# A graph layer's group loop: six groups a turn, five of them with a TensorE chunk, and a weighing step in four column groups

## The chip, the cores and the metric

One core of one Trainium2 chip. The metric is the device time of one execution in microseconds (us). Engines are called by their short names: PE is TensorE, DVE is VectorE, ACT is ScalarE, POOL is GpSimd, SP is SyncE, which here only issues DMAs; a q behind a name (SPq, ACTq) is the engine's instruction queue issuing DMAs.

## The reference

12,500 nodes with 32 features, 200,000 edges sorted by destination, 86 relations. Per edge: a message through a relation-weighted sum of 16 basis matrices, and a scalar attention; per node: the sum of its edges' messages, plus a self-loop term of its last edge's source, relu, a residual and a layer norm. Cut to what matters:

```python
x = h[src]
y = h[dst]
c = w_comp[etype]
xb = jnp.einsum('ei,bio->ebo', x, weight)
msg = jnp.einsum('eb,ebo->eo', c, xb)
x_hat = x @ A1_w.T + A1_b
y_hat = y @ A2_w.T + A2_b + rel_emb[etype]
a = jnp.tanh(jax.nn.relu(jnp.sum(x_hat * y_hat, axis=-1) / scale))
nei = jax.ops.segment_sum(a[:, None] * msg, dst, num_segments=N)
...
curr = h[src[last_e]] @ self_loop_weight
h_new = jnp.where((in_deg > 0)[:, None], nei + curr, jnp.zeros_like(nei))
return jax.nn.relu(h_new)
...
x = _layernorm(x + _L0_gnn_ref(...), axis=-1)
```

## The kernel before

The edges are cut into 261 groups (`NG`) of six chunks (`FC`) of 128 edges; the last group has three chunks with edges. Every engine runs the same loop over groups in its own program order, and semaphores tie the engines together. Group g sits in slot `g % SLOTS` of an eight-slot ring (`SLOTS = 8`); a loop turn is eight groups, with the first eight groups written out ahead of the loop and the last thirteen behind it.

For one group:

- **Source rows.** POOL fetches the rows `x[src]` of a chunk with one indirect DMA (`gather`, line 566), 128 rows each, into `f_x`. The first 48 gathers (eight groups) are issued in the setup; a later group's gathers wait until the group eight places earlier has been scattered, and for its indices `f_src`. In the slots of `TAKEN` (six of eight) the sixth chunk is not gathered: PE sums it out of the whole node table with 30 bf16 matmuls against one-hot rows (`table_sum`, line 885), ACT makes the one-hots in two passes (`hot`, lines 732 and 734), DVE picks and folds the result into `f_x` (`pick`, line 1083, `choose`, line 1090). The 30 matmuls are cut into pieces over two groups (`TABLE_PIECES`), 22 or 23 of them in each group.
- **Destination and relation rows.** SP loads index rows and six windows of a table into a ring of `RS = 4` places (lines 474, 475, 496); DVE makes a one-hot (`one_hot`, line 1077, two groups ahead) and PE multiplies (`lookup`, line 844).
- **Score.** DVE multiplies and sums (`score`, lines 1098 and 1102), ACT takes tanh (line 697), DVE forms weights (line 1118) and spreads them over 16 bases and 21 nodes in two pieces (`spread`, line 1125).
- **Scatter.** PE multiplies `f_x` by the spread weights (line 859): 24 fp32 matmuls with 32 stationary columns, which go in turn to the four 32-row parts of the output. ACT copies the result to `f_z` (`copy_z`, line 705).
- **Weighing.** PE multiplies each of four parts of `f_z` (stationary, 126 columns) by the basis weights `wz` (32 columns moving), and a 32-row part by `ws`, all summed in one place (`weigh`, lines 866 and 867). ACT copies it (`copy_h`, line 712); PE places it in a window of 128 nodes (`place`, line 872); DVE adds it to the accumulator (`add_h`, line 1148).

PE's order in a group is scatter(g), place(g-2), lookup(g+2), weigh(g-1), table pieces. DVE's is score(g), weights, pick(g+1), add_h(g-4), choose(g+1), spread(g).

Before the loop, tables are built and stored to DRAM (line 490), SP and ACT load the first four places of the ring from it (lines 496 and 691), ACT copies the turned edge flags (line 674) into an array whose innermost index is the chunk, and ACT and DVE clear the accumulator (lines 684 and 1067); DVE waits for both clears ahead of its first one-hot. The parts of x for the table sums are split in the first two groups (`leave_x`, line 1132 on DVE, `split_x`, line 667 on ACT). After the loop the accumulator is turned, added to x and normalised.

Of the kernel before, what the change touches and what calls it, by code (L numbers as in the profile page):

```python
# [34 lines left out]
def build(nc, x, src, dst, etype, weight, w_comp, w_self, a1_w, a1_b, a2_w, a2_b, rel_emb, src_cols, chunk_bases, base_rows, out):  # L35
# [48 lines left out]
    ZBANK = 4  # L84
    SLOTS = 8
    RS = 4
# [17 lines left out]
    TAKEN = (0, 1, 2, 4, 5, 6)  # L104
# [3 lines left out]
    CYCLE = 4  # L108
    VR = 2
    HOTS = 2  # L110
    SUMS = 3
    TABLE_PIECES = (((LEAD, 0, 23),), ((LEAD - 1, 23, 30), (LEAD, 0, 15)), ((LEAD - 1, 15, 30), (LEAD, 0, 8)), ((LEAD - 1, 8, 30),))
# [20 lines left out]
    assert QROW <= P and SLOTS % 2 == 0 and HSPAN == 2 * NPART * TB and SLOTS <= ENDG <= 2 * SLOTS and NTAKEN % VR == 0 and NTAKEN % HOTS == 0 and NTAKEN % SUMS == 0 and SLOTS % CYCLE == 0 and all(k % CYCLE < 3 for k in TAKEN) and 4 * NTAKEN == 3 * SLOTS and 3 * HT == 30  # L133
    assert HCOL + GWIN <= 512 and HWCOL + D <= 512 and HW <= 512
    assert 2 * FC == 3 * ZBANK and 2 * LBANK * EPP <= 1024 and EP <= EPP
# [9 lines left out]
    with ExitStack() as ctx:  # L145
# [45 lines left out]
        f_edge = sb("f_edge", [P, 2, NCH], BF16)  # L191
        f_edge_turned = f_edge[:].rearrange("p s (q a) -> p s a q", a=CPP)
        f_last = f_edge[:, 0, :]
        f_loc = f_edge[:, 1, :]
# [16 lines left out]
        f_h = sb("f_h", [PLACES, D], F32)  # L211
        f_pl = sb("f_pl", [PLACES, 2, GWIN], F32)
# [68 lines left out]
        z_part = [((0, ZBANK), (ZBANK, FC)), ((0, FC - ZBANK), (FC - ZBANK, FC))]  # L281
# [3 lines left out]
        table_ps = [ps[b][:, 0:HW] for b in (3, 6, 7)]  # L285
# [67 lines left out]
        weighed = sem("weighed")  # L353
        h_copied = sem("h_copied")
# [71 lines left out]
        def z_at(k, c):  # L426

            flat = (k % 2) * FC + c
            return ps[flat // ZBANK], (flat % ZBANK) * ZC

# [21 lines left out]
        def _(sp):  # L452
# [39 lines left out]
            def load_q(g, k):  # L492
                _, base = nc.values_load_multi_w_load_instructions(bases[0:1, bass.ds(BROW * g, FC)], engines=[mybir.EngineType.SP],
                                                                   skip_runtime_bounds_check_because=IN_RANGE)
                for c in range(FC):
                    sp.dma_start(f_rhs[QP:KL, k, c].rearrange("n a c -> n (a c)"), q_dram[bass.ds(base[c], QW_ROWS), :]).then_inc(rows_loaded[k], 16)  # L496
# [4 lines left out]
            for k in range(0, RS, 2):  # L501
                load_q(k, k)
# [21 lines left out]
            with sp.Else():  # L524
# [4 lines left out]
                def turn(i, first, groups, last):  # L529
                    for k in range(first, groups):  # L530
# [4 lines left out]
                        load_q(g, k % RS)  # L535
# [244 lines left out]
        def _(pe):  # L780
# [66 lines left out]
            def scatter(g, k, peel):  # L847

                if not (peel and k < 1):
                    pe.wait_ge(z_copied, 2 * g)  # L850
# [451 lines left out]
```

## Time and profile before

| what | value |
|---|---|
| median of 3 runs | 1795.27 us (1794.06 to 1796.03) |
| profiled execution, its own time | 1797.86 us |
| its span in the trace | 1796.0 us |
| PE busy | 1663.0 us (93%) |
| PE weight loads busy | 1303.4 us (73%) |
| DVE busy | 1426.1 us (79%) |
| ACT busy | 828.1 us (46%) |
| POOL busy | 1329.6 us (74%) |

The span runs from the first to the last instruction in the trace; the profiled execution's own time is 1.9 us more. A busy share is a mean over setup, loop and end, which have different limits. Issuing a DMA is not counted as busy on SP and ACT, but POOL's gathers are, since POOL itself writes their descriptors.

### The profile page before, as it was taken

To read this page: it belongs to the slowest core of one execution; us is meant where nothing else is said; L and a number is where in the kernel's file an instruction comes from. 1 tells how busy PE (TensorE), PEld (TensorE's weight loads), DVE (VectorE), ACT (ScalarE), POOL (GpSimd) and SP (SyncE) were. 2 spreads that over 40 slices of the span, in tenths; PEclk is the share of its full clock that TensorE was granted. 3 is DMA by queue.
4 is the path that set the end of the run, shared out by engine and by line. 5 is a ranking of instruction groups with operands and counts; after the bars stand their busy time and mean duration, and the time that the engine had idled before them with its cause. 6 is when DMAs were issued, how large, how long until landed. Compare 5 with 4: busy or idle time off the path is not lost.

```text
span 1796.0 us, 74403 instructions
## 1 busy us (share of the span) xinstructions
PE 1663.0 (93%) x26166; PEld 1303.4 (73%) x26166; DVE 1426.1 (79%) x3104; ACT 828.1 (46%) x1487; POOL 1329.6 (74%) x1398
## 2 busy tenths in 40 slices
PE   3299999999999999999999999999999999999877
PEld 3277777777777777777777777777777777777666
DVE  7688888888887877777887788788778877878864
ACT  6654445544545444444544444444444444445311
POOL 7677777777777777777777777777777777777762
PEclk9599999999999999999999999999999999999955
DMA  8244444444444444444444444444344344444311
GB/s 203 62 100 99 95 93 95 94 97 93 96 89 87 96 89 87 90 87 90 90 96 88 83 92 89 90 89 92 84 88 97 89 86 90 88 89 90 77 31 37
DMA packets 235015, 161.61 MB, mean 90 GB/s; under 512 B 147253, under 2 KB 210693, under 8 KB 234801
## 3 DMA queue, kind: packets, MB, share of 16 engines
q1 hardware_dynamic: 161940, 76.27, 19.6%
q10 hardware_dynamic: 28970, 62.16, 13.1%
q0 software_dynamic: 44064, 22.65, 10.2%
q8 instruction: 24, 0.39, 0.1%
q14 instruction: 17, 0.14, 0.0%
HBM read 154.05 MB, written 6.77 MB: 90 GB/s over the span
## 4 chain that ended last, share of the span: by engine, by line
POOL 62%; issue 22%; PE 7%; SPq 2%; DVE 2%; DMA 2%; ACT 1%; POOLq 1%; ACTq 0%; DVEq 0%
POOL f_x L566 62%; PE ps L885 2%; PE ps L859 1%; PE ps L940 1%; SPq L496 1%; DMA xr<-in_x 1%; PE ps L866 1%; POOLq L595 1%; DVE q L1125 1%; PE ps L844 1%; ACT q L650 0%; ACT acc L684 0%; ACT f_edge L674 0%; PE ps L867 0%; ACTq L691 0%
## 5 line engine op out<-in xcount | busy, mean ns | idle before, releaser
L566 POOL DMA_INDIRECT f_x<-in_x,f_src x1377 | 1318.3, 957 | 426.9 <-issue 416.4
L885 PE MATMUL ps<-qf,qr 125*128 125x320 bf16 x3720 | 766.0, 299 | 0.0
L1125 DVE TENSOR_TENSOR q<-ps,f_sa 128x1344 f32<-128x1344 f32 (+1 forms) x522 | 605.9, 1202 | 8.2
L885 PE MATMUL ps<-qr 125*128 125x320 bf16 x1860 | 557.5, 300 | 0.0
L885 PEld LDWEIGHTS ps<-qf,qr 125*128 125x128 bf16 x3720 | 353.9, 98 | 132.3
L859 PE MATMUL ps<-q,f_x 128*32 128x84 f32 (+1 forms) x12528 | 356.2, 248 | 66.6 <-DVE q L1125 63.4
L859 PEld LDWEIGHTS ps<-q,f_x 128*32 128x32 f32 x12528 | 275.0, 111 | 156.0 <-DVE q L1125 86.5
L697 ACT ACTIVATE f_th<-f_sc 128x6 f32<-128x6 f32 x261 | 53.4, 204 | 667.7 <-DVE f_sc L1102 667.7
L732 ACT ACTIVATE qr<-q,iota_neg 125x1280 bf16<-125x1280 f16 x186 | 253.5, 1363 | 87.6 <-PE ps L885 50.0
L1098 DVE TENSOR_TENSOR f_prod<-ps,f_x 128x198 f32<-128x198 f32 x261 | 94.5, 362 | 238.1 <-DMA f_x<-in_x,f_src 125.7
L866 PE MATMUL ps<-wz,f_z 128*126 128x32 f32 x2088 | 280.7, 279 | 0.0
L866 PEld LDWEIGHTS ps<-wz,f_z 128*126 128x126 f32 x2088 | 257.7, 195 | 1.1 <-issue 1.1
L734 ACT ACTIVATE qr<-qr,ones 125x1280 bf16<-125x1280 bf16 x186 | 253.4, 1362 | 6.1
L885 PEld LDWEIGHTS ps<-qr 125*128 125x128 bf16 x1860 | 181.7, 98 | 71.0
L705 ACT COPY f_z<-ps 128x420 f32<-128x420 f32 (+1 forms) x522 | 193.8, 425 | 70.1 <-PE ps L859 64.5
L844 PEld LDWEIGHTS ps<-f_rhs,f_oh 128*128 128x128 bf16 x4698 | 140.8, 97 | 73.2 <-issue 73.2
L844 PE MATMUL ps<-f_rhs,f_oh 128*128 128x49 bf16 x4698 | 169.3, 186 | 20.5 <-DVE f_oh L1077 20.5
L1090 DVE TENSOR_REDUCE f_x<-f_sel 128x32 f32<-128x320 f32 x186 | 132.1, 710 | 5.9
L1077 DVE TENSOR_SCALAR f_oh<-f_rows,iota_p 128x768 bf16<-128x768 bf16 x261 | 113.1, 434 | 20.7 <-issue 14.1
L1083 DVE SCALAR_TENSOR_TENSOR f_sel<-iota_r,f_hcol,ps 128x320 f32<-128x320 f32 x186 | 100.4, 540 | 13.3 <-PE ps L885 13.3
L867 PE MATMUL ps<-ws,f_z 32*126 32x32 f32 x522 | 106.4, 284 | 0.0
L1118 DVE SCALAR_TENSOR_TENSOR f_sa<-f_th,f_s 128x126 f32<-128x126 f32 x261 | 73.8, 283 | 39.6 <-ACT f_th L697 29.4
(124 smaller groups left out, 894.6 us busy)
## 6 DMA issues: line engine op xcount, KB each, us to landing
q<-source_places ACTq DMA_DIRECT2D x186, 320.0 KB
f_rows<-edge_relation SPq DMA_DIRECT2D x261, 144.0 KB
f_rhs<-q_table SPq DMA_DIRECT2D x1554, 9.2 KB
f_x<-in_x,f_src POOLq DMA_INDIRECT x1377
f_rows<-edge_window_row SPq DMA_DIRECT2D x261, 48.0 KB
f_src<-in_src_cols SPq DMA_DIRECT2D x254, 3.0 KB, 2.0
q_table<-q SPq DMA_DIRECT2D x5, 643.1 KB
out<-qr SPq DMA_DIRECT2D x5, 280.0 KB
```

Of the source, the lines that this page charges most:

```text
L566: return nc.gpsimd.indirect_dma_start(into, None, table, bass.IndirectOffsetOnAxis(ap=index, axis=0))
L705: nc.scalar.copy(f_z[:, k % 2, :, lo:hi, :].rearrange("p b c n -> p c b n"), bank[:, at:at + (hi - lo) * ZC].rearrange("p (c b n) -> p c b ...
L732: nc.scalar.activation(f_hot[:, o % HOTS, :], f_vr[0:NPART, o % VR, :], ACT.Square, bias=iota_neg[0:NPART, 0:1]).then_inc(hot_squared, 1)
L734: nc.scalar.activation(f_hot[:, o % HOTS, :], f_hot[:, o % HOTS, :], ACT.Relu, bias=ones[0:NPART, 0:1], scale=-1.0).then_inc(hot_ready, 1)
L844: last = nc.tensor.matmul(vq_ps[k % 2][:, c, :], f_oh[:, k % 2, c * P:(c + 1) * P], f_rhs[:, k % RS, c, a, :], start=(a == 0), stop=(a == 2))
L859: last = nc.tensor.matmul(bank[j * D:(j + 1) * D, at + lo:at + ZC], f_x[:, k % SLOTS, c, 0:D], fw2[:, k % 2, c, j * JB * WIN + lo:(j + 1) ...
L866: nc.tensor.matmul(hw_ps[k % 2], f_z[:, k % 2, 1 + b].rearrange("p c n -> p (c n)"), wz[:, b, :], start=(b == 0), stop=False)
L867: nc.tensor.matmul(hw_ps[k % 2], f_z[0:D, k % 2, 0].rearrange("p c n -> p (c n)"), ws[:], start=False, stop=True).then_inc(weighed, 1)
L885: last = nc.tensor.matmul(table_ps[o % SUMS], f_hot[:, o % HOTS, t * P:(t + 1) * P], x3[a][:, t * HW:(t + 1) * HW], start=(n == 0), stop=( ...
L1077: nc.vector.tensor_scalar(f_oh[:, k % 2, :], f_rows[:, k % RS, :], iota_p[0:KL, 0:1], None, ALU.is_equal).then_inc(onehots, 1)
L1090: nc.vector.tensor_reduce(f_x[:, k % SLOTS, FC - 1, 0:D], f_sel[:].rearrange("p h d -> p d h"), AX_X, ALU.add).then_inc(chosen, 1)
L1125: nc.vector.tensor_tensor(f_w[:, k % 2, lo:hi, 1:NB + 1, :], vq_ps[k % 2][:, lo:hi, 0:NB].rearrange("p c (b o) -> p c b o", o=1).broadcast ...
```

## The change

- The ring has six slots and the loop turn six groups; five of six groups have a chunk summed by PE (`TAKEN`), in place of six of eight. The ring of table rows has three places. PE's tables are cut into 27 matmuls in five groups and 15 in one, and they stand in two parts (`TABLES_EARLY`, `TABLES_LATE`).
- Weighing is turned round: `wz` (32 columns) is stationary, `f_z` (126 columns) moves, and the four products go to the four 32-row parts of one bank; `ws` is added to the first. ACT copies that to `f_ht`, and one matmul with a stack of four identities (`stack`) sums the four parts (`sum_weighed`). It stands between the two parts of the tables.
- The scattered sums lie three chunks to a bank instead of four, so a group has two banks for itself, and scatter waits for the copies of the group before last instead of the last.
- DVE picks and folds the coming group's chunk ahead of the score instead of in the middle of the weights.
- The edge flags are stored as they come out of the turn (chunk index outside); readers take a strided column.
- Two DMAs from a zero tile clear the accumulator; DVE's wait for it moves to the first `add_h`. SP and ACT share the first loads of places 0 and 1; SP loads place 2. The split of x starts ahead of the first group.

```diff
-    ZBANK = 4
-    SLOTS = 8
-    RS = 4
+    ZBANK = 3
+    SLOTS = 6
+    RS = 3
...
-    TAKEN = (0, 1, 2, 4, 5, 6)
+    TAKEN = (0, 1, 2, 3, 4)
...
-    TABLE_PIECES = (((LEAD, 0, 23),), ((LEAD - 1, 23, 30), (LEAD, 0, 15)), ((LEAD - 1, 15, 30), (LEAD, 0, 8)), ((LEAD - 1, 8, 30),))
+    TABLES_EARLY = (((LEAD, 0, 12),), ((LEAD - 1, 15, 30),), ((LEAD - 1, 12, 28),), ((LEAD - 1, 9, 25),), ((LEAD - 1, 6, 22),), ((LEAD - 1, 3, 19),))
+    TABLES_LATE = (((LEAD, 12, 15),), ((LEAD, 0, 12),), ((LEAD - 1, 28, 30), (LEAD, 0, 9)), ((LEAD - 1, 25, 30), (LEAD, 0, 6)),
+                   ((LEAD - 1, 22, 30), (LEAD, 0, 3)), ((LEAD - 1, 19, 30),))
...
-            for k in range(0, RS, 2):
-                load_q(k, k)
+            for k in range(RS):
+                load_q(k, k, HC if k < RS - 1 else FC)
...
+            sp.dma_start(accT[:, 0:clear].rearrange("d (r c) -> d r c", c=2 * UW),
+                         zero[HP:HP + D, :].rearrange("d (o c) -> d o c", o=1).broadcast_to([D, clear // (2 * UW), 2 * UW])).then_inc(acc_clear, 16)
...
-                nc.scalar.copy(f_edge_turned[:, :, n * LBANK:n * LBANK + width, :], turned_ps[n][:, :, 0:width, 0:EP]).then_inc(last_copied, 1)
+                nc.scalar.copy(f_edge[:, :, n * LBANK:n * LBANK + width, :], turned_ps[n][:, :, 0:width, 0:EP]).then_inc(last_copied, 1)
...
-            for lo, hi in ((EW + 1, 3 * EW + 1), (4 * EW + 1, ROWS)):
-                nc.scalar.activation(accT[:, lo:hi], zero[HP:HP + D, 0:1].broadcast_to([D, hi - lo]), ACT.Copy).then_inc(acc_clear, 1)
...
+            def copy_ht(g, k, first):
+                act.wait_ge(weighed, g + 1)
+                if not first:
+                    act.wait_ge(hw_summed, g)
+                nc.scalar.copy(f_ht[:], hwt_ps[k % 2]).then_inc(ht_copied, 1)
...
                         tanh(g, k)
+                        if not (peel and k < 2):
+                            copy_ht(g - 2, k - 2, peel and k == 2)
...
-                if not (peel and k < 1):
-                    pe.wait_ge(z_copied, 2 * g)
                 if not (peel and k < 2):
+                    pe.wait_ge(z_copied, 2 * g - 2)
...
-                    nc.tensor.matmul(hw_ps[k % 2], f_z[:, k % 2, 1 + b].rearrange("p c n -> p (c n)"), wz[:, b, :], start=(b == 0), stop=False)
-                nc.tensor.matmul(hw_ps[k % 2], f_z[0:D, k % 2, 0].rearrange("p c n -> p (c n)"), ws[:], start=False, stop=True).then_inc(weighed, 1)
+                    nc.tensor.matmul(hwt_ps[k % 2][b * D:(b + 1) * D, :], wz[:, b, :], f_z[:, k % 2, 1 + b].rearrange("p c n -> p (c n)"), start=True, stop=(b > 0))
+                nc.tensor.matmul(hwt_ps[k % 2][0:D, :], ws[:], f_z[0:D, k % 2, 0].rearrange("p c n -> p (c n)"), start=False, stop=True).then_inc(weighed, 1)
+
+            def sum_weighed(g, k):
+                pe.wait_ge(ht_copied, g + 1)
+                nc.tensor.matmul(hw_ps[k % 2], f_ht[:], stack[:], start=True, stop=True).then_inc(hw_summed, 1)
...
-            dve.wait_ge(acc_clear, 4)
```

On PE, inside one group of the loop, from the place step to the middle of the tables, before (`wz,f_z` and `ws,f_z` are the weighing, `qf,qr` and `qr` the tables; 126x32 is 126 stationary columns by 32 moving):

```order
L872 MATMUL ps<-f_pl,f_h 32x128
L840 REGISTER_ALU
L844 MATMUL ps<-f_rhs,f_oh 128x49 x18
L866 MATMUL ps<-wz,f_z 126x32 x4
L867 MATMUL ps<-ws,f_z 126x32
```

The same stretch now, with the last rows of the early tables, the summing matmul (`stack,f_ht`) and the first of the late tables:

```order
L895 MATMUL ps<-f_pl,f_h 32x128
L860 REGISTER_ALU
L861 ISA
L864 MATMUL ps<-f_rhs,f_oh 128x49 x18
L885 MATMUL ps<-f_z,wz 32x126 x4
L886 MATMUL ps<-f_z,ws 32x126
...
L908 MATMUL ps<-qf,qr 128x320 x2
L908 MATMUL ps<-qr 128x320
L908 MATMUL ps<-qf,qr 128x320
L890 MATMUL ps<-stack,f_ht 126x32
L908 MATMUL ps<-qf,qr 128x320
```

The five weighing matmuls have changed their stationary side, and a sixth, which depends on a copy by ACT, stands in the middle of the tables.

On DVE, from the last step of the setup to the first group's score, before (`f_off<-f_offi` is the last of the index work, `acc` the accumulator, `f_oh` the one-hots):

```order
L1065 SCALAR_TENSOR_TENSOR f_off<-f_offi,place_n,f_off 126x261
L1067 MEMSET acc 32x2305
L1067 MEMSET acc 32x2304
...
L1077 TENSOR_SCALAR f_oh<-f_rows,iota_p 128x768 x2
L1105 TENSOR_TENSOR f_s<-f_edge,iota_r 128x126
L1098 TENSOR_TENSOR f_prod<-ps,f_x 128x198
L1077 TENSOR_SCALAR f_oh<-f_rows,iota_p 128x768
```

And now:

```order
L1096 SCALAR_TENSOR_TENSOR f_off<-f_offi,place_n,f_off 126x261
...
L1166 TENSOR_TENSOR qr<-xr,qf 125x1600
L1166 TENSOR_TENSOR q<-xr,qf 125x1600
L1105 TENSOR_SCALAR f_oh<-f_rows,iota_p 128x768 x2
L1138 TENSOR_TENSOR f_s<-f_edge,iota_r 128x126
L1126 TENSOR_TENSOR f_prod<-ps,f_x 128x198
L1105 TENSOR_SCALAR f_oh<-f_rows,iota_p 128x768
```

The two clears are gone from DVE, and the first two pieces of the split of x stand ahead of the first one-hot.

## Rows read from the trace of the kernel before

**Rows 1.** The page: busy tenths of each engine in 40 slices.
```profile
PE   3299999999999999999999999999999999999877
...
POOL 7677777777777777777777777777777777777762
```

**Rows 2.** The page: the chain that ended last, shares by engine.
```profile
POOL 62%; issue 22%; PE 7%; SPq 2%; DVE 2%; DMA 2%; ACT 1%; POOLq 1%; ACTq 0%; DVEq 0%
```

**Rows 3.** Stretches: start:end, length, then busy us by engine, clock, DMA.
```profile
200.00:300.00 100.00, 100.00 (x1617) 78.59 (x1618) 85.20 (x186) 50.16 (x90) 75.92 (x80) 1.00 0.48 96
1300.00:1400.00 100.00, 96.39 (x1522) 74.67 (x1522) 80.05 (x178) 47.68 (x87) 75.67 (x80) 1.00 0.40 88
```

**Rows 4.** Waits from 300 to 1600 us: total us, times, longest.
```profile
DVE f_prod L1098 <- DMA f_x<-in_x,f_src: 102.2, 58, 2.7
...
POOL f_x L566 <- PE ps L859: 0.3, 1, 0.3
```

**Rows 5.** Timeline of POOL: start us, us, what, idle before.
```profile
76.72 1.82 POOL L566 DMA_INDIRECT f_x<-in_x,f_src  x1 [5.83 <-PE ps L859]
...
92.09 0.94 POOL L566 DMA_INDIRECT f_x<-in_x,f_src  x1 [0.91 <-PE ps L859]
...
1745.98 0.95 POOL L566 DMA_INDIRECT f_x<-in_x,f_src  x1 [0.30 <-issue]
```

**Rows 6.** Timeline of PE, one group at full load.
```profile
203.05 0.43 PE L885 MATMUL ps<-qf,qr 125*128 125x320 bf16 x2
203.41 1.10 PE L859 MATMUL ps<-q,f_x 128*32 128x105 f32 x46
...
205.13 1.04 PE L866 MATMUL ps<-wz,f_z 128*126 128x32 f32 x8
206.44 0.31 PE L885 MATMUL ps<-qr 125*128 125x320 bf16 x1
...
209.53 1.10 PE L859 MATMUL ps<-q,f_x 128*32 128x105 f32 x46
```

**Rows 7.** Timeline of DVE at the loop's start.
```profile
68.77 0.75 DVE L1077 TENSOR_SCALAR f_oh<-f_rows,iota_p 128x768 bf16<-128x768 bf16 x2 [14.13 <-issue]
...
70.52 0.56 DVE L1077 TENSOR_SCALAR f_oh<-f_rows,iota_p 128x768 bf16<-128x768 bf16 x1
...
71.93 2.32 DVE L1125 TENSOR_TENSOR q<-ps,f_sa 128x1344 f32<-128x1344 f32 x2
74.17 1.81 DVE L1132 TENSOR_TENSOR qr<-xr,qf 125x1600 f32<-125x1600 f32 x1
```

**Rows 8.** Timeline of ACT in the setup.
```profile
43.61 11.32 ACT L674 COPY f_edge<-ps 128x870 bf16<-128x870 bf16 x3
...
57.27 3.12 ACT L680 COPY f_rhs<-rel 96x3528 bf16<-96x3528 bf16 x1
...
60.42 6.98 ACT L684 ACTIVATE acc<-zero 32x4608 f32<-32x4608 f32 x2
```

**Rows 9.** Timeline of SP's queue, in the setup and in one group.
```profile
34.51 11.05 SPq L490 DMA_DIRECT2D q_table<-q  x10
51.38 7.86 SPq L496 DMA_DIRECT2D f_rhs<-q_table  x12
...
1207.94 0.35 SPq L527 DMA_DIRECT2D f_src<-in_src_cols  x1
...
1210.34 3.00 SPq L496 DMA_DIRECT2D f_rhs<-q_table  x6
```

**Rows 10.** The page: DMA issues, KB each, us to landing.
```profile
f_src<-in_src_cols SPq DMA_DIRECT2D x254, 3.0 KB, 2.0
q_table<-q SPq DMA_DIRECT2D x5, 643.1 KB
```

**Rows 11.** The page: a group of instructions; busy us, mean ns of one, idle before.
```profile
L859 PE MATMUL ps<-q,f_x 128*32 128x84 f32 (+1 forms) x12528 | 356.2, 248 | 66.6 <-DVE q L1125 63.4
```

**Rows 12.** Timeline of PE: the last group's scatter.
```profile
1753.25 1.93 PE L859 MATMUL ps<-q,f_x 128*32 128x105 f32 x46 [0.32 <-issue]
```

More of the change, by code:

```diff
@@ L746, in _ @@
             with act.Else():
+                for n in range(SPIECE):
+                    split_x(n, 1)
                 def turn(i, groups, peel, end):
@@ L754, in turn @@
                             copy_h(g - 2, k - 2, peel and k == 2)
+                        if peel and k == 1:
+                            for n in range(SPIECE):
+                                split_x(n, 2)
                         if taken(i, k + LEAD + 1, peel, end) is not None:
@@ L758, in turn @@
                             hot(i, k + LEAD, peel, end)
-                        if peel and 1 <= k <= 2:
-                            for n in range(SPIECE):
-                                split_x(n, k)
                 turn(0, SLOTS, True, False)
@@ L854, in scatter @@
                     pe.wait_ge(w_ready, 2 * g + h + 1)
-                    for c in range(*z_part[k % 2][h]):
+                    for c in range(*z_part[h]):
                         bank, at = z_at(k, c)
@@ L880, in table_sum @@
                         pe.wait_ge(x_split, 3 * SPIECE)
-                    if not (peel and o < SUMS):
-                        pe.wait_ge(picked, m - SUMS + 1)
+                    if not (peel and o < HOTS):
+                        pe.wait_ge(picked, hot_before(m, o) + 1)
                 for n in range(first, end):
                     t, a = n // 3, n % 3
-                    last = nc.tensor.matmul(table_ps[o % SUMS], f_hot[:, o % HOTS, t * P:(t + 1) * P], x3[a][:, t * HW:(t + 1) * HW],
+                    last = nc.tensor.matmul(table_ps[o % HOTS], f_hot[:, o % HOTS, t * P:(t + 1) * P], x3[a][:, t * HW:(t + 1) * HW],
                                             start=(n == 0), stop=(n == 3 * HT - 1))
@@ L920, in turn @@
                             weigh(g - 1, k - 1)
-                        for ahead, first, stop in TABLE_PIECES[k % CYCLE]:
+                        for ahead, first, stop in TABLES_EARLY[(k + LEAD) % CYCLE]:
+                            if taken(i, k + ahead, peel, end) is not None:
+                                table_sum(i, k + ahead, peel, first, stop)
+                        if not (peel and k < 1):
+                            sum_weighed(g - 1, k - 1)
+                        for ahead, first, stop in TABLES_LATE[(k + LEAD) % CYCLE]:
                             if taken(i, k + ahead, peel, end) is not None:
@@ L924, in _ @@
                 pe.wait_ge(rel_spread, 1)
+                pe.wait_ge(stacked, 1)
                 lookup(0, 0, 0)
@@ L1145, in add_h @@
                 dve.wait_ge(placed, g + 1)
-                if not first:
+                if first:
+                    dve.wait_ge(acc_clear, 32)
+                else:
                     dve.wait_ge(h_added, g)
@@ L1221, in _ @@
                 dve.wait_ge(place_made, 2)
+                for n in range(SPIECE):
+                    leave_x(n, 0)
                 for k in range(2):
```

95 lines of the change are left out of this document (53 added, 42 removed).

## The prediction, made before the change was run

> **What bounds the kernel now.** I read the busy slices first. PE shows nine tenths nearly everywhere and POOL seven, so PE looks like the bound [rows 1]. The chain that ended last says otherwise: 62% of the span is POOL's gathers and 22% "issue", which here is the step between two gathers [rows 2]. The stretches settle it: at 200 to 300 us PE has no idle time at all, at 1300 to 1400 us it idles 3.6 us in 100, while POOL's busy time is the same 75.7 to 75.9 us in both, all the room that its fixed step between gathers leaves [rows 3]. So there are two phases. Early on PE is full and eats a store of gathers that POOL laid up during the setup; later the store is gone and everything waits for POOL: from 300 to 1600 us DVE's score waits 102.2 us for gathers, POOL 0.3 us for anybody [rows 4].
>
> POOL's pace is even: from the gather at 92.09 us, the 59th of 1377, to the start of the last at 1745.98 us are 1318 steps in 1653.9 us, 1.255 us each [rows 5]. PE's pace is that of its full phase: scatter to scatter, 203.41 to 209.53 us, 6.12 us with 22 table matmuls. The 22 lie between 206.44 and some 209.44 us, 0.136 us each, so a group with 23 takes 6.26 and the mean is 6.19 us [rows 6]. POOL needs 42 gathers for eight groups, 6.59 us a group; that is why it is the later bound.
>
> **Gathers.** Before: 48 in the setup, 30 turns of 42, and 69 in the last thirteen groups: 1377. After: 36 in the setup, 41 turns of 31, and 31 + 12 + 3 = 46 in the last nine: 1353. Twenty-four fewer, 30 us at 1.255 each, if POOL never stands still. But POOL also starts its second stretch with twelve fewer laid up, so what counts is when the first gather behind the setup starts (I call it R) and how many are left: before R = 76.72 us [rows 5] and 1329, now 1317. From R on they take 1317 × 1.255 = 1652.8 us.
>
> **The setup.** R is the end of group 0's scatter. Before, DVE's first one-hot starts at 68.77 us after 14.13 us of idleness [rows 7], which is the wait for ACT's clear, from 60.42 to 67.40 us, behind 11.32 us for three copies of edge flags and 3.12 us for a spread copy [rows 8]. Now the clear is off ACT and DVE. The flag copies write neighbours instead of a stride: between their old 3.8 us each and, by the 3528 elements of the spread copy in 3.12 us, 0.8 us each; even at the old price ACT's spread copy ends at 60 us, at the new one at 50, so it no longer decides. The next thing that is late is the ring of table rows: SP's twelve loads go out from 51.38 to 59.24 us [rows 9], and place 2, SP's last six, is wanted by the one-hot inside group 0's score. With 2.0 us to landing [rows 10] that is 61.2 us. Both pieces of the first split (1.8 us each [rows 7]) run between 51.4 and 55 us under these loads. From that inner one-hot to the end of the spread was 70.52 to 74.25 us, and to POOL's release at 76.72 us another 2.47 [rows 5, 7], 6.2 us together: R = 67.4 us.
>
> Two bounds on this. If SP issues at its steady rate, 3.00 us for six [rows 9], R is 65.5. But the clear now goes out from SP ahead of the indices of group 6, without which POOL cannot go on: 32 × 12,628 × 4 bytes = 1.62 MB. The table stores, five of 643 KB and a remainder, move 3.6 MB from 34.51 us until the loads that wait for them go out at 51.38 us, 0.21 MB a us [rows 9, 10]. At that rate the clear takes 7.6 us, from 59.2 to 66.8, and the indices land at about 69; at half of it, 76.5. I take R = 69. Group 7's gathers wait for group 1's scatter next, which has the second split (3.6 us) ahead of it and comes, I estimate, 0.6 us late. POOL's end: 69 + 0.6 + 1652.8 = 1722.4 us instead of 1745.98 + 0.95 = 1746.9: 24.5 us earlier.
>
> **Does PE stay below POOL?** POOL's new pace is 31 × 1.255 / 6 = 6.48 us a group. PE's group:
> - Tables: 25 instead of 22.5 matmuls, +0.34 us.
> - Weighing out: from 205.13 to 206.44 us, -1.31 us [rows 6].
> - Weighing in, which no row shows. The nearest is the scatter: also 32 stationary columns, also going round the four parts. Its 46 records take 1.10 us, 24 ns each [rows 6]; one lasts 248 ns, and 12,528 of them fill 356.2 us [rows 11], so they run side by side. With 126 columns for a mean of 89, 34 ns: eight records 0.27 us. The two for `ws` go to one part only and have nothing beside them: 4 × 34 ns each, 0.27 us. Together 0.54 us.
> - Entering and leaving that shape: the scatter begins at 203.41 us, when the tables' last pair (from 203.05, 0.43 long) is about to end, not 0.136 us behind its last start at 203.19 [rows 6], so a switch costs 0.09 us; two, 0.18 us.
> - The sum: two records like the old weighing's ten in 1.31 us, 0.26 us.
>
> 6.19 + 0.34 - 1.31 + 0.54 + 0.18 + 0.26 = 6.20 us, 0.28 under POOL. If a switch cost the whole remaining length of the matmul ahead, 0.43 - 0.14 = 0.29 us, two would cost 0.58 instead of 0.18, and PE's group 6.60 us (rival 1). The Trainium skill, TensorEngine Tiling (Array Packing), section Key Properties, says that changing the tiling mode drains TensorE, which speaks against a weighing that enters and leaves the four-column mode in the middle of a group; the trace agrees that a switch costs something, 0.09 us.
>
> The bounds of the new weighing: 0.44 us if the `ws` pair hides half of itself, and, if nothing runs side by side, ten records at 4 × 34 ns, 1.36 us, which makes 7.0 us a group. I take the low side, since the scatter has the same shape.
>
> **The new waits.** The summing matmul waits for ACT's copy, which stands behind the next group's tanh, which stands behind that group's score and its gather; 11 to 14 table matmuls, and the next scatter, are queued behind it. From a gather's landing to that copy I estimate 1.9 us (from the one-hot inside the score to the spread, tanh between, are 1.41 us [rows 7]; the multiply ahead and the copy behind come to it). Then sum 0.26, late tables 1.5 to 1.9, scatter to lookup 1.72 (203.41 to 205.13 us [rows 6]), weighing 0.7 and early tables 2.1 come to some 6.5 us until the next such wait, against 6.28 between two groups of five gathers. So PE falls 0.2 us further behind in such a group and catches up in the one with 15 tables and the one with six gathers: the wait sets where PE stands behind POOL, not the pace. With three places, SP's rows for a group go out after a gather lands and take from 1207.94 to 1213.34 us to issue [rows 9] and 2.0 us to land [rows 10], 7.4 us, so they come about 1 us after the score that wants them. That too is a fixed lag behind the gather. Picks ahead of the score cost nothing while DVE waits for gathers anyway (102.2 us [rows 4]); without that cover they would delay the score by as much as they spare the weights. The lag I price at 1 us at the very end; the shorter weighing of the last groups gives as much back.
>
> **Sum.** The profiled span 1796.0 - 24.5 = 1771.5 us, its own time 1773.4 us. The profiled execution is 2.6 us above the median of the runs, so the median should be 1795.27 - 24.5 = 1770.8 us.
>
> **Rivals.**
> 1. *Weighing does not overlap, or drains more; PE becomes the bound; slower.* PE must do the groups from about 79 us on (group 2's scatter, some 10 us behind R), the last five without tables (6.20 - 3.4 = 2.8 us each), and from the last scatter to the end are 1796.0 - 1753.25 = 42.8 us [rows 12]. With p us a group: 79 + 253p + 14 + 42.8. It leaves POOL's time at p = 6.47, equals the kernel before at 6.56, and gives 1806 us at the 6.60 of two full drains and 1907 us at 7.0. For it: no row shows the new shapes, and the early phase shows that PE has nothing to give. Against: the scatter's 24 ns. Chance 15% for slower; 20% for p between 6.47 and 6.54, 1772 to 1790 us, as small stalls (a one-hot that is wanted at once in the turn with 15 tables, the summing wait) eat the 0.28 us.
> 2. *The setup does not get shorter*, because SP's longer program or the clear holds up the loop: R as before, 76.7: 77.3 + 1652.8, 16.8 us earlier instead of 24.5, 1778.5 us. For it: the clear sits ahead of POOL's indices in SP's queue. Chance 12%; it lies inside the range.
> 3. *The change does nothing to the time*, since the fewer gathers are paid back by the smaller store and the new chain: within 0.2%, 1791.7 to 1798.9 us, needs PE at 6.55 to 6.57. Chance 5%.
>
> **How the numbers follow.** Forecast (POOL bound, R of 65.5 to 72): 48%, 1766 to 1774 us; rival 2: 12%; between: 20%; no change 5%; slower 15%. A change under 0.2% (3.6 us) can't be told from none. Faster 0.80, same 0.05, slower 0.15. The low end is R = 65.5 and a cheaper end by 3 us, 1764 us; the upper end, 1791, leaves the last two cases out.
>
> **What would show it.** Right: POOL's gathers at 1.255 us with no wait from about 80 us to the end, the first behind the setup near 69 us, 1353 in all; the new weighing's ten records in 0.5 to 0.6 us; PE idle again in the later stretches. Wrong: POOL waiting for scatters in mid-run (PE is the bound), weighing records one after another, or DVE's one-hots waiting for rows so long that the score trails the gathers by more than a group.

## The result and the profile after

The changed kernel takes 1774.38 us (median of 4 runs, 1772.92 to 1776.34) where the kernel before takes 1795.65 in the same comparison: ratio 0.9884, 95% interval 0.987 to 0.9899, 21.3 us less. Its profiled execution has a span of 1771.8 us, 24.2 under that of before.

The page of the changed kernel: the busy line, the chain that ended last by engine, POOL's gathers, the two lines of the new weighing, and the issue of the large clearing transfer, which takes 10.6 us to land.

```profile
PE 1653.3 (93%) x27408; PEld 1175.2 (66%) x27408; DVE 1461.0 (82%) x3151; ACT 927.6 (52%) x1794; POOL 1306.4 (74%) x1374
...
POOL 51%; PE 24%; issue 18%; ACT 2%; SPq 2%; DMA 2%; DVE 1%; POOLq 1%; DVEq 0%; ACTq 0%
...
L576 POOL DMA_INDIRECT f_x<-in_x,f_src x1353 | 1295.1, 957 | 429.2 <-issue 407.8
...
L885 PE MATMUL ps<-f_z,wz 128*32 128x126 f32 x2088 | 111.8, 285 | 0.3 <-ACT f_z L712 0.3
...
L886 PE MATMUL ps<-f_z,ws 32*32 32x126 f32 x522 | 104.6, 280 | 0.0
...
acc<-zero SPq DMA_DIRECT2D x1, 1496.0 KB, 10.6
```

POOL's busy time is the same share as before, and the gathers are 24 fewer, as counted. PE's share of the chain has grown from 7 to 24%: followed back from the end, it runs through POOL down to about 500 us and through PE ahead of that, where in the kernel before it ran through POOL down to about 223 us. PE keeps up with POOL in the changed kernel too, but it has less to spare. What answers to [rows 5] is POOL's timeline: the first gather behind the setup, the first of the next group, and the last.

```profile
71.67 0.94 POOL L576 DMA_INDIRECT f_x<-in_x,f_src  x1 [13.63 <-DMA f_src<-in_src_cols]
...
79.92 0.94 POOL L576 DMA_INDIRECT f_x<-in_x,f_src  x1 [2.32 <-PE ps L878]
...
1725.09 0.96 POOL L576 DMA_INDIRECT f_x<-in_x,f_src  x1 [0.30 <-issue]
```

From 79.92 to 1725.09 us are 1311 steps, 1.255 us each. So the pace is the old one, with no standing still behind 80 us, and the time comes apart like this. POOL's last gather ends at 1726.05 instead of 1746.93 us, 20.9 earlier: twelve fewer gathers behind R are 15.1, R itself is 5.05 earlier (71.67 for 76.72), and the waits between R and the last gather are 0.8 less (1653.42 us less 1316 x 1.255, against 1669.26 less 1328 x 1.255). The other 3.3 us are the end: from the last gather to the end are 45.75 us, before 49.07.

The stretches that answer to [rows 3]: PE now idles in both, a little over 1 us in 100 early and 2.7 late.

```profile
200.00:300.00 100.00, 98.77 (x1684) 70.11 (x1676) 86.58 (x190) 57.91 (x110) 75.62 (x81) 1.00 0.43 97
...
1300.00:1400.00 100.00, 97.28 (x1615) 67.83 (x1612) 82.54 (x183) 54.21 (x105) 75.60 (x80) 1.00 0.42 96
```

One group of PE in the second phase, what answers to [rows 6]: scatter, lookup, the weighing of eight and two records, table matmuls, the summing matmul among them, and the next scatter.

```profile
1005.96 1.10 PE L878 MATMUL ps<-q,f_x 128*32 128x105 f32 x46
...
1007.20 0.64 PE L864 MATMUL ps<-f_rhs,f_oh 128*128 128x49 bf16 x18
1007.77 0.42 PE L885 MATMUL ps<-f_z,wz 128*32 128x126 f32 x8
1008.12 0.40 PE L886 MATMUL ps<-f_z,ws 32*32 32x126 f32 x2
1008.45 0.45 PE L908 MATMUL ps<-qf,qr 125*128 125x320 bf16 x2
...
1010.50 0.30 PE L908 MATMUL ps<-qf,qr 125*128 125x320 bf16 x1
1010.63 0.30 PE L890 MATMUL ps<-stack,f_ht 128*126 128x32 f32 x2
1010.77 0.30 PE L908 MATMUL ps<-qf,qr 125*128 125x320 bf16 x1
...
1012.37 1.10 PE L878 MATMUL ps<-q,f_x 128*32 128x105 f32 x46
```

The weighing runs from 1007.77 to 1008.45 us, 0.68 instead of 1.31. Scatter to weighing is 1.81 us where it was 1.72, so I put the cost of entering the new shape at 0.09; all of it lies between the lookup's start and the weighing's. The sum takes 0.14: the table matmuls around it start 0.27 apart instead of 0.136. The group has 27 table matmuls and takes 6.41 us.

The start of the loop in the changed kernel, SP's queue (start, time to issue):

```profile
59.09 0.76 SPq L510 DMA_DIRECT2D acc<-zero  x1
59.90 0.60 SPq L512 DMA_DIRECT2D acc<-zero  x1
62.43 0.81 SPq L537 DMA_DIRECT2D f_src<-in_src_cols  x1
63.39 2.51 SPq L477 DMA_DIRECT2D f_rows<-edge_window_row  x1
65.95 2.45 SPq L478 DMA_DIRECT2D f_rows<-edge_relation  x1
69.88 2.84 SPq L499 DMA_DIRECT2D f_rhs<-q_table  x6
```

and DVE's one-hots for places 2 and 0, with the first group's last spread between them:

```profile
60.29 0.42 DVE L1105 TENSOR_SCALAR f_oh<-f_rows,iota_p 128x768 bf16<-128x768 bf16 x1 [3.14 <-DMA f_rhs<-q_table]
...
61.58 2.32 DVE L1159 TENSOR_TENSOR q<-ps,f_sa 128x1008 f32<-128x1008 f32 x2
...
74.14 0.42 DVE L1105 TENSOR_SCALAR f_oh<-f_rows,iota_p 128x768 bf16<-128x768 bf16 x1 [6.31 <-DMA f_rhs<-q_table]
```

Behind the clear the two `f_rows` loads take 2.5 us each to issue, later 0.35 to 0.41; the indices of group 6, issued at 62.43 us, free POOL only at 71.67; and the rows of group 3 come 6.31 us late. Group 0's scatter had ended at 65.2 us. The clear, then, is what holds the loop's start.

### The profile page after: what moved, and what is told of

It is laid out like the page before. It is cut to its first block, busy times and chain, and to the rows that moved or that the text cites. A ratio compares the mean times of both kernels' runs of the same rounds, so it can differ in the third digit from the quotient of the medians.

```text
span 1771.8 us, 78079 instructions
## 1 busy us (share of the span) xinstructions
PE 1653.3 (93%) x27408; PEld 1175.2 (66%) x27408; DVE 1461.0 (82%) x3151; ACT 927.6 (52%) x1794; POOL 1306.4 (74%) x1374
## 4 chain that ended last, share of the span: by engine, by line
POOL 51%; PE 24%; issue 18%; ACT 2%; SPq 2%; DMA 2%; DVE 1%; POOLq 1%; DVEq 0%; ACTq 0%
POOL f_x L576 51%; PE ps L908 13%; PE ps L878 4%; PE ps L864 2%; PE ps L970 1%; PE ps L885 1%; PE ps L886 1%; DMA xr<-in_x 1%; ACT qr L747 1%; SPq L499 1%; ACT qr L745 1%; PE ps L890 1%; PE ps L895 0%; POOLq L605 0%; ACT q L660 0%
## 5 line engine op out<-in xcount | busy, mean ns | idle before, releaser
L908 PE MATMUL ps<-qf,qr 125*128 125x320 bf16 x4200 | 892.4, 300 | 13.5 <-ACT qr L747 12.6
L908 PE MATMUL ps<-qr 125*128 125x320 bf16 x2100 | 627.6, 299 | 0.0
L1159 DVE TENSOR_TENSOR q<-ps,f_sa 128x1008 f32<-128x1008 f32 x522 | 606.2, 1203 | 8.3
L908 PEld LDWEIGHTS ps<-qf,qr 125*128 125x128 bf16 x4200 | 403.8, 102 | 193.7 <-issue 42.4
L745 ACT ACTIVATE qr<-q,iota_neg 125x1280 bf16<-125x1280 f16 x210 | 286.1, 1362 | 134.1 <-PE ps L908 87.2
L747 ACT ACTIVATE qr<-qr,ones 125x1280 bf16<-125x1280 bf16 x210 | 286.1, 1362 | 6.9
L712 ACT COPY f_z<-ps 128x315 f32<-128x315 f32 x522 | 197.7, 437 | 0.0
L725 ACT COPY f_h<-ps 126x32 f32<-126x32 f32 x261 | 49.1, 188 | 217.8 <-PE ps L890 200.6
L885 PE MATMUL ps<-f_z,wz 128*32 128x126 f32 x2088 | 111.8, 285 | 0.3 <-ACT f_z L712 0.3
L886 PE MATMUL ps<-f_z,ws 32*32 32x126 f32 x522 | 104.6, 280 | 0.0
## 6 DMA issues: line engine op xcount, KB each, us to landing
acc<-zero SPq DMA_DIRECT2D x1, 1496.0 KB, 10.6
```

The costliest lines, as they stand in the source:

```text
L712: nc.scalar.copy(f_z[:, k % 2, :, lo:hi, :].rearrange("p b c n -> p c b n"), bank[:, at:at + (hi - lo) * ZC].rearrange("p (c b n) -> p c b ...
L745: nc.scalar.activation(f_hot[:, o % HOTS, :], f_vr[0:NPART, o % VR, :], ACT.Square, bias=iota_neg[0:NPART, 0:1]).then_inc(hot_squared, 1)
L747: nc.scalar.activation(f_hot[:, o % HOTS, :], f_hot[:, o % HOTS, :], ACT.Relu, bias=ones[0:NPART, 0:1], scale=-1.0).then_inc(hot_ready, 1)
L885: nc.tensor.matmul(hwt_ps[k % 2][b * D:(b + 1) * D, :], wz[:, b, :], f_z[:, k % 2, 1 + b].rearrange("p c n -> p (c n)"), start=True, stop= ...
L886: nc.tensor.matmul(hwt_ps[k % 2][0:D, :], ws[:], f_z[0:D, k % 2, 0].rearrange("p c n -> p (c n)"), start=False, stop=True).then_inc(weighe ...
L908: last = nc.tensor.matmul(table_ps[o % HOTS], f_hot[:, o % HOTS, t * P:(t + 1) * P], x3[a][:, t * HW:(t + 1) * HW], start=(n == 0), stop=( ...
```

## The experiments

Theory: POOL's gathers are the bound, R and the number of gathers behind it set the end, and the new weighing matters only in that it keeps PE's group under POOL's 6.48 us. Rivals: PE is the bound and the shorter weighing is itself the gain; or the flags are what brought the loop forward.

**The old weighing in the changed kernel.**

```diff
-    matmul(hwt_ps[k % 2][b * D:(b + 1) * D, :], wz[:, b, :], f_z[:, k % 2, 1 + b], ...)   # and ws into part 0
+    matmul(hw_ps[k % 2], f_z[:, k % 2, 1 + b], wz[:, b, :], start=(b == 0), stop=False)   # and ws, stop=True
-    copy_ht(...); sum_weighed(...)
```

> The changed kernel with the old weighing (five products with 126 stationary columns, no summing matmul, no copy of the four parts). Theory (POOL is the bound only as long as PE's group stays under 6.48 us): PE's full group goes from the 6.26 us measured in the changed kernel, by +1.31 - 0.68 - 0.27, to 6.62 us, above POOL's 6.48, so PE becomes the bound, POOL waits for scatters all through, and the time is about 84.6 + 1.7 + 250 x 6.62 + 26 for the last four groups' gathers + 49 = 1815 us, 1803 to 1827 with 0.05 us either way. Rival (POOL bound with room to spare, the weighing not needed): 1774 + 3 for the longer end = 1777 us.

Measured 1815.66 us, ratio 1.0105 (1.0088 to 1.0122). Its chain that ended last, and PE's weighing at 304.78 us and 180 groups later, 6.586 us a group:

```profile
PE 84%; issue 5%; DVE 4%; ACT 3%; SPq 1%; DMA 1%; DVEq 1%; ACTq 0%
```

```profile
304.78 0.40 PE L882 MATMUL ps<-ws,f_z 32*126 32x32 f32 x2
...
1490.31 0.40 PE L882 MATMUL ps<-ws,f_z 32*126 32x32 f32 x2
```

Late in the loop PE still has no idle time to speak of, 0.3 us in 100:

```profile
1300.00:1400.00 100.00, 99.67 (x1554) 77.46 (x1553) 82.86 (x177) 47.13 (x85) 75.60 (x81) 1.00 0.39 96
```

Without the new weighing the rest of the change makes the kernel 19 us slower than before (1796.83 us in this comparison): PE is the bound through the whole loop.

**Four gathers instead of five in each taken group**, once in the changed kernel and once in the kernel before: how long is each, if POOL has time?

```diff
-    for c in range(... FC - 1 if k in TAKEN else FC):
+    for c in range(... FC - 2 if k in TAKEN else FC):      # and the counts that the score waits for
```

> The changed kernel with POOL gathering four chunks instead of five in each taken group (the fifth chunk keeps what lay there, so that part of the input is not computed with); PE, DVE and ACT do all they did. Theory (POOL is the bound of the changed kernel; PE's full group is 6.26 us): POOL's pace falls to 26 x 1.255 / 6 = 5.44 us a group, PE becomes the bound at 6.26, POOL waits for scatters: 84.6 + 1.7 + 250 x 6.26 = 1651 us at group 250, then some 30 us of gathers and the end of 46: 1727 us, 1710 to 1735. Rival (PE sets the changed kernel's time already): 1774.

> The kernel before with the same omission: four gathers instead of five in each taken group (that part of the input is not computed with). Theory (POOL bounds the kernel before too, PE's full group is 6.18 us): POOL's pace falls from 6.59 to 36 x 1.255 / 8 = 5.65 us a group, PE is the bound at 6.18 us: 90.6 - 4 + 250 x 6.18 = 1632 us at group 250, then some 20 us of gathers and an end of 49: 1701 us, 1690 to 1712; that would be less than the changed kernel with the same omission, so that PE alone had lost by the change. Rival (PE bounds the kernel before): 1795.

Measured 1733.37 us (0.9649, 0.9633 to 0.9665) and 1716.18 us (0.9566, 0.9548 to 0.9584; the single runs lie further apart than elsewhere, 1709 to 1719, and the median is 4 us above what I gave). Waits of POOL from 300 to 1600 us and two of PE's places 192 groups apart, in the changed kernel with four gathers:

```profile
POOL f_x L576 <- PE ps L878: 194.6, 131, 1.8
```

```profile
237.58 0.27 PE L895 MATMUL ps<-f_pl,f_h 126*32 126x128 f32 x1
...
1439.49 0.27 PE L895 MATMUL ps<-f_pl,f_h 126*32 126x128 f32 x1
```

and in the kernel before with four gathers:

```profile
233.52 0.27 PE L872 MATMUL ps<-f_pl,f_h 126*32 126x128 f32 x1
...
1420.88 0.27 PE L872 MATMUL ps<-f_pl,f_h 126*32 126x128 f32 x1
```

The two kernels get faster by 41 and by 79 us for nothing but fewer gathers, so POOL bounds both. PE's own group is 6.260 us after and 6.184 before, in a profiled execution that is the fastest of its four, 7 us under their median. For PE alone the change is thus a loss of some 0.05 to 0.08 us a group, and without POOL's bound the kernel before is the faster by 17 us. In the loop the change pays since it takes 0.11 us a group (6.59 to 6.48) from POOL.

**A shorter weighing in the kernel before**: products of one and of two of the four relation blocks left out, and two of them cut to one moving column with every instruction kept. The first that I ran left out two.

```diff
-    for b in range(JB):        # the products with wz
+    for b in range(JB // 2):   # in the second kernel range(JB - 1); in the third wz[:, b, 0:D if b < 2 else 1]
```

> The kernel before with two of the four relation blocks' products left out of the weighing (that part of the sum is not computed), so PE's weighing is about half as long, some 0.5 us a group. Theory (POOL bounds the kernel before): gathers go on at 1.255 us, and only the last three weighings behind the last gather give time: 1 to 3 us under 1795.6, so 1792 to 1795. Rival (PE bounds it, and the shorter weighing is by itself the gain): 0.5 us x 261 groups, up to 130 us, at the least 20 us less: under 1775.

> The kernel before with one of the four relation blocks' products left out of the weighing (that part of the sum is not computed). With two left out the kernel took 1852 us, PE stood still for some 6 us at the first scatter of a turn, the profile's instruction queue shows 284 transfers instead of 24, and the granted clock was 0.9. Theory (the loop's instructions are fetched anew each turn, and that alone costs; the shorter weighing itself gives nothing, since POOL is the bound): either the queue shows over 200 transfers and the time is 1835 to 1855, or some 24 and it is 1792 to 1796; nothing between. Rival (TensorE's clock falls because PE has less to do): half the effect, 24 transfers, a clock of 0.93 and 1815 to 1830.

> The kernel before with all its instructions, but the products of two of the four relation blocks have one moving column instead of 32 (the other columns of that part are not computed). Theory (the fetching of instructions made the kernel with two products left out slow): with the same number of instructions as the kernel before, the queue shows some 24 transfers and the time is 1791 to 1797 us, the same as before, since POOL is the bound whatever the weighing takes. Rival (less work for PE lowers the clock): over 1810 us at a clock under 0.95, if the two products get shorter at all. Second rival (PE bounds the kernel before): under 1785.

Measured: two left out 1852.3 us (1.0307, 1.0289 to 1.0324), which neither side had expected; one left out 1793.77 us (0.9992, 0.9982 to 1.0001); one moving column 1795.87 us (1.0002, 0.9993 to 1.0011). The page of the slow one has this line of its queues and this PE row, at the head of a turn:

```profile
q8 instruction: 284, 4.65, 1.0%
```

```profile
336.51 1.95 PE L859 MATMUL ps<-q,f_x 128*32 128x105 f32 x46 [5.81 <-issue]
```

PE stands for 5.8 us before the first scatter of this turn with nothing to wait for, such a stand comes 22 times from 300 to 1600 us, 133.4 us in all, and PE works at a lower granted clock behind it (0.64 from 336.5 to 348 us). The instruction queue moved 284 pieces where the kernel before moved 24, nearly nine more for each of the 30 turns; I read that as the loop loaded anew in each turn. That kernel therefore says nothing on the weighing. Of the other two, with 23 and 24 pieces, one does. The products with `wz`, 1.04 us in the kernel before [rows 6], with one left out and with one moving column:

```profile
206.47 0.82 PE L866 MATMUL ps<-wz,f_z 128*126 128x32 f32 x6
```

```profile
204.00 1.02 PE L866 MATMUL ps<-wz,f_z 128*126 128x32 f32 x8
```

With one moving column instead of 32 in half of its products the weighing is hardly shorter, 1.28 us (204.00 to 205.28) for 1.31, so that run tests nothing of what a shorter weighing is worth. With one product left out it takes 1.09 us (206.47 to 207.56), and 0.22 us in each of 261 groups would be 57 us if PE were the bound; the time fell by 2.0 us, which the interval does not tell from none. In the kernel before, a shorter weighing by itself is not the gain.

**The clear from ACT's queue.**

```diff
-    sp.dma_start(accT[:, 0:clear] ..., zero ...).then_inc(acc_clear, 16)      # behind SP's row loads
+    act.dma_start(accT[:, 0:clear] ..., zero ...).then_inc(acc_clear, 16)     # behind ACT's row loads
```

> The changed kernel with one edit: the two transfers that clear acc go out from ACT's queue, behind ACT's six row loads, instead of from SP ahead of the indices of group 6. Theory (the clear in SP's queue holds the loop's first gather): in the changed kernel group 0's scatter ends at 65.2 us, but the first gather behind the setup starts at 71.67 and the next group's waits 2.32 us more; without the clear ahead of the indices and of place 0's new rows the first is at 65.5 to 67 us and the second wait is under 1 us, so the time is 6 to 8.5 us under the changed kernel's 1774.4: 1766 to 1768. Rival (SP's issuing or the scatters hold it, the clear lies beside them): first gather still at 70 to 72 us, 1774 us.

Measured 1775.44 us (0.9882, 0.9866 to 0.9899): no gain. My reason, that SP's queue was the place where the indices stood behind the clear, was too narrow. SP's twelve row loads, DVE's one-hot for place 2 and POOL's first gather:

```profile
49.93 14.91 SPq L499 DMA_DIRECT2D f_rhs<-q_table  x12
```

```profile
67.02 0.42 DVE L1106 TENSOR_SCALAR f_oh<-f_rows,iota_p 128x768 bf16<-128x768 bf16 x1 [10.49 <-DMA f_rhs<-q_table]
```

```profile
72.81 2.10 POOL L569 DMA_INDIRECT f_x<-in_x,f_src  x1 [15.71 <-PE ps L879]
```

The clear went out at 54.5 us, and now SP's row loads, in another queue, take 14.91 us to issue instead of 8.50, and place 2's rows come 10.49 us late. It is the transfer that holds up others, not its place in a queue. The Trainium skill, DMA: Bandwidth & Descriptors, section Issuing engines are not separate DMA queues, says that transfers started by different engines run on the same DMA engines and interleave; this run agrees, and by that sentence I should have expected it.

**The clear twice.**

```diff
+    sp.dma_start(acc[0:D, 0:clear] ..., zero ...).then_inc(acc_again, 16)     # same size, right behind the first
```

> The changed kernel with a second transfer of the clear's size right behind the large one (zeros into another 32 partitions of acc that nobody reads any more). Theory (every later transfer, the indices of group 6 and the row loads among them, stands behind the bytes of the clear): the first gather of the loop, 71.67 us in the changed kernel, starts 7 to 10 us later, at 79 to 82, and the time is 1780 to 1785. Rival (the first gather hangs on the scatter and on SP's issuing, one more issue of 0.8 us): 72.5 us and 1774 to 1776.

Measured 1781.87 us (0.9927, 0.9912 to 0.9942), and the first gather:

```profile
80.47 0.94 POOL L579 DMA_INDIRECT f_x<-in_x,f_src  x1 [23.57 <-DMA f_src<-in_src_cols]
```

8.8 us later for as many bytes again, 7.5 us in the time.

**The clear back on ACT and DVE**, and then with two more edits.

```diff
-    sp.dma_start(accT ..., zero ...)                                  # both transfers
+    nc.scalar.activation(accT[:, lo:hi], zero ..., ACT.Copy)          # two pieces on ACT, two memsets on DVE, as before
```

> The changed kernel with the clear put back on ACT and DVE as it was before, all else as changed. Theory (the new flag copies, 2.94 us instead of 11.32 us, had already taken ACT off the path; the transfer that replaced the clear is a loss): ACT's spread copy ends at 48.3 us, its 7 us of clear at 55.3, its six row loads land some 5 us later than in the changed kernel, at about 61.6 us, the first gather behind the setup starts at 66 to 69 us and the time is 3 to 7 us under the changed kernel's 1774.4: 1767 to 1771. Rival (the clear by transfer is what made the setup shorter): first gather at 73 to 77 us, 1776 to 1780.

Measured 1769.96 us (0.9847, 0.9831 to 0.9864), first gather at 67.49 us: 4.4 us less than the changed kernel, with R 4.2 us earlier. The clear by transfer, a part of the change, is a loss.

```diff
-    dve.wait_ge(acc_clear, 4)                      # ahead of the loop; the first add_h keeps its own
-    load_q(k, k, HC if k < RS - 1 else FC)         # SP; ACT: for k in range(RS - 1)
+    load_q(k, k, HC)                               # SP; ACT: for k in range(RS)
```

> The kernel with the clear on the engines (1770.0 us, first gather of the loop at 67.49) with two more edits: DVE does not wait for ACT's clear (only the first addition does), and ACT sends three of place 2's six row loads, so that SP and ACT send nine each. Theory (the first gather hangs on group 0's scatter, that on the one-hot for place 2's rows, that on the loads and on DVE's start): DVE's splits go 2.8 us earlier, place 2's rows land 1.5 us earlier, the first gather of the loop starts at 64 to 66 us, and the time is 1.5 to 3.5 us less: 1766 to 1768.5. Rival (something else holds the scatter): 1770.

Measured 1767.66 us (0.9845, 0.9828 to 0.9861): the fastest here, 28 us under the kernel before, though the last two edits by themselves can't be told from none: they moved the first gather by 0.8 us, to 66.69, where I expected 64 to 66. The first gather and the last:

```profile
66.69 2.10 POOL L569 DMA_INDIRECT f_x<-in_x,f_src  x1 [9.11 <-PE ps L874]
...
1717.95 0.94 POOL L569 DMA_INDIRECT f_x<-in_x,f_src  x1 [0.30 <-issue]
```

**The flag copies four times over.**

```diff
+    for r in range(4):     # the last one counts for DVE
         nc.scalar.copy(f_edge[:, :, ...], turned_ps[n] ...).then_inc(last_copied, 1)
```

> The changed kernel with each of ACT's four flag copies done four times over (their doing again adds no result), so that they cost 2.94 + 8.8 us, as much as the old form's 11.3. Theory, the prediction's (even at the old price the flags no longer decide, since the clear ahead of SP's indices does): ACT's spread copy ends at 57 us instead of 48.3, ACT's row loads land at 63 to 64 us, group 0's scatter ends at 69 to 71, and the first gather still starts at 71 to 74 us: 1774 to 1777. Rival (the shorter copies are what brought the loop forward): everything behind them 8.8 us later, the first gather at 78 to 80 us and 1781 to 1783 us.

Measured 1780.17 us (0.9917, 0.99 to 0.9933), between the two: 5.8 us slower for 10.7 us of copies (13.66 instead of 2.94). That is the old form's price: its four copies took from 43.61 to 57.17 us, 13.56, and the 11.3 that I had named are three of them [rows 8]. ACT's loads, DVE's second one-hot and POOL's first gather:

```profile
56.68 6.36 ACTq L701 DMA_DIRECT2D f_rhs<-q_table  x6
```

```profile
69.94 0.42 DVE L1108 TENSOR_SCALAR f_oh<-f_rows,iota_p 128x768 bf16<-128x768 bf16 x1 [9.79 <-DMA f_rhs<-q_table]
```

```profile
76.53 2.10 POOL L576 DMA_INDIRECT f_x<-in_x,f_src  x1 [21.00 <-PE ps L881]
```

ACT's row loads now go out beside the clear, and the one-hot that wants them comes some 10 us late. The first gather, at 76.53 us, is back where the kernel before had it, at 76.72.

**The kernel before, without DVE's wait for the clear.**

```diff
-    dve.wait_ge(acc_clear, 4)      # ahead of the loop; now in the first add_h
```

> The kernel before with one edit: DVE does not wait for ACT's clear ahead of the loop, only the first addition into acc does. Theory (the start of the loop sets the end, us for us, also in the kernel before): the one-hots start at 58 instead of 68.77 us, the lookups at 60.4, and group 0's tanh then stands behind ACT's clear, at 67.4 instead of 71.37 us; so the first gather of the loop comes 4 us earlier than 76.72, and the time is 3 to 5 us under the kernel before: ratio 0.997 to 0.9985. Rival (an earlier start is eaten by a later wait): ratio 1.000.

Measured 1791.74 us (0.9978, 0.9969 to 0.9987), 4.0 us less, with the first gather at

```profile
73.24 1.82 POOL L566 DMA_INDIRECT f_x<-in_x,f_src  x1 [1.96 <-PE ps L859]
```

instead of 76.72 us. An earlier R is an earlier end there as well.

## Why the prediction was right, point by point

**POOL is the bound, at 1.255 us a gather.** Right, and shown: the pace is the same to the end; with fewer gathers the time falls by 41 us, and from R to the start of the last gather are 1650.8 to 1652.6 us in the five variants with 1353 gathers whose R I moved (66.69, 67.49, 72.81, 76.53 and 80.47 us) and 1653.4 in the changed kernel, where 1316 steps of 1.255 are 1651.6. R plus the count is the end.

**Gathers.** 36 in the setup, 1353 in all, 15.1 us behind R: right.

**R.** Predicted 69 us and 0.6 of wait behind it; measured 71.67 and 2.32. The mechanism was right (place 2's rows late next, their one-hot at 60.3 us for 61.2 predicted, and the clear ahead of POOL's indices), the size not: the term "7.6 us, from 59.2 to 66.8" was taken from the rate of the table stores, and the clear takes 10.6 us to land. What I had not seen is that it also holds up the rows of group 3, and so the second scatter. POOL's end came 3.6 us later than predicted for it.

**"Even at the old price" the flags no longer decide.** Wrong as said. With copies at the old cost the kernel loses 5.8 us, because ACT's row loads stand behind the copies and then meet the clear, and R is within 0.2 us of what it was before the change. So with the clear as a transfer nothing of the earlier R is left without the shorter copies; the prediction had put it down to the clear's leaving ACT and DVE, and the transfer in its place cost 4.4 us. The new price was right: 0.74 us each for 0.8 predicted.

**PE's group.** Predicted 6.20, measured 6.26, still under POOL. The weighing with both switches is 0.68 + 0.09 = 0.77 us for 0.72 predicted, so the choice of the scatter as the nearest row, rather than ten records in a row at 1.36, was right; rival 1 failed on that choice, and the old weighing, 0.33 us more a group, shows what it would have cost. The ten records take 0.68 us, over the 0.5 to 0.6 that were to be the sign of being right. One reading behind the choice proves less than it says: that records overlap in time does not show that they run side by side, for the old weighing's overlap as well (2088 of 279 ns in 280.7 us of busy time); what told was the 24 ns from one start to the next. The sum was over-sized, 0.14 for 0.26. What the prediction put among rival 1's small stalls and not into the sum is there, 0.13 us a group, and 6.19 + 0.34 - 1.31 + 0.77 + 0.14 + 0.13 = 6.26. One turn of the early phase, between the scatters at 198.02 and 235.58 us, shows where: groups with 27 table matmuls take 6.40 us, and the one with 15 should take 6.40 - 12 x 0.136 = 4.77.

```profile
198.02 1.18 PE L878 MATMUL ps<-q,f_x 128*32 128x105 f32 x47
...
200.94 0.45 PE L908 MATMUL ps<-qf,qr 125*128 125x320 bf16 x2 [0.36 <-issue]
...
203.34 1.33 PE L878 MATMUL ps<-q,f_x 128*32 128x105 f32 x47
...
209.97 1.10 PE L878 MATMUL ps<-q,f_x 128*32 128x105 f32 x46
...
235.58 1.18 PE L878 MATMUL ps<-q,f_x 128*32 128x105 f32 x47
```

The short group takes 5.32 us, 0.36 of it before its table matmuls (from 300 to 1600 us the profile puts 30 such waits down to ACT's one-hot, 10.4 us in all), and the one behind it 6.63; the turn of six, 37.56 us, is 6.26 a group.

**The room to PE's bound** was judged too large. The formula of rival 1, 79 + 253p + 14 + 42.8, gives 1802 us for the 6.586 of the old weighing and 1720 for 6.26, and the spans of those two kernels were 1818.1 (1813.6 in the median execution) and 1732.1, 12 to 16 more. By that, PE would have been the bound from some 6.41 us a group, not 6.47, and the change no gain from some 6.51. The forecast had 0.15 us to spare, not 0.27.

**The new waits set a lag, not the pace.** As far as the trace shows, right. From 900 to 1600 us DVE's one-hots wait 72.0 us, 86 times, for rows, as said some 1 us each; POOL does not wait for PE there at all.

```profile
DVE f_oh L1105 <- DMA f_rhs<-q_table: 72.0, 86, 2.5
```

That the lag alone costs 1 us at the end was not tested by itself; nor were the two banks for a group's sums, the picks ahead of the score and the two parts of the tables taken out one at a time.

**The end.** Predicted unchanged, measured 3.3 us shorter. Two things meet there. The last weighings, each in the chain, are shorter. And the granted clock from the last gather's end to the end of the span is 0.59 on average after and 0.50 before, the lower of its two levels (1.2 for 2.4 GHz). In the 20 us ahead of those stretches PE was busy for 11.8 us at 0.74 after, and for 15.4 us at 0.50 before. A stretch of the first 11 us behind the last gather, in the changed kernel and in the variant with even loads:

```profile
1730.00:1735.00 5.00, 3.64 (x70) 2.30 (x68) 3.23 (x6) 1.60 (x7) 0.00 (x0) 0.94 0.00 0
```

```profile
1725.00:1730.00 5.00, 4.35 (x68) 2.94 (x62) 0.91 (x4) 1.11 (x4) 0.00 (x0) 0.50 0.01 3
```

In that variant the clock stayed at 0.50 to the end, and from the last gather's end to the end of the span were 48.2 us (1767.1 - 1718.9), 0.9 under before's. So I put most of the 3.3 us down to the clock and not to the change; it is not to be counted on. For the same reason the clear on ACT and DVE (clock 0.54, 48.2 us), whose last gather comes 5.6 us before the changed kernel's (1719.45 for 1725.09), shortens the span by 3.2 only.

**The sum.** 24.5 us predicted for the span, 24.2 measured: two misses that cancel by luck, R and the waits behind it 3.6 us too early, the end 3.3 too long. The medians differ by 21.3, since the profiled execution of before lies 2.2 us above its median and that of after 0.6 below; the median of 1774.4 us lies at the upper edge of the forecast's 1766 to 1774.

**The rivals.** Rival 2, R as before, was half of what happened, counted at POOL's end (3.6 us late, where the rival would have made it 7.7), through the clear that it named. Rival 3 did not occur.

## What to carry to other kernels

An engine that only issues gathers at a fixed step can bound a loop while another looks busier, as POOL did here at 74% against PE's 93%; what counts then is the moment of its first gather in the loop and the number behind it, and another engine may get slower as long as it stays under that pace, as PE did. A transfer of a megabyte and a half beside the small loads that start a loop cost 4.4 us here, as much from ACT's queue as from SP's, and a second one 7.5 more: clear with an engine that idles. An experiment that leaves instructions out of a loop must be read with the instruction queue's line first, and one that shortens a step must show that the step got shorter.

## What the runs showed of the hardware

- Leaving four matmul records out of each group made a loop reload its instructions: 284 pieces of 16.4 KB (4.65 MB) instead of 24, nearly nine a turn, with some 6 us of TensorE standing at the head of a turn (22 times, 133.4 us in all), and the kernel 56 us slower. One product less, and the same products with fewer columns, did not. The Trainium skill, Advanced Engine Details and Errata, section ISA Cache, gives cache lines of 16 KB, which the size of the pieces agrees with. Why this loop, which is shorter than the one before, no longer stayed is open.
- The clear of 1496 KB from one SBUF tile to another took 10.6 us to land from SP and 10.8 from ACT, and with a second one behind it the gather that waits for the next small load started 8.8 us later.
- Four-column weighing: eight records of 126 moving columns in 0.35 us, 44 ns each; entering the shape from the lookups 0.09 us. The Trainium skill, TensorEngine Tiling (Array Packing), section Key Properties, says that a change of tiling mode drains TensorE; the trace agrees that the entry costs something, but that the 0.09 us are this drain is my reading.
- The old weighing's records, 126 stationary columns, hardly care for the moving ones: with 1 instead of 32 moving columns in four of the eight, the eight took 0.95 us for 0.97.
